# Moving two token tiles' shared units behind the last expert tile, and the late stores to SyncE

**Trace summary.** One profiled execution on the slowest core, in us unless ns is written; L12 is line 12 of the kernel. 1 busy time (PEld: TensorE's weight loads), 2 busy tenths in 40 slices (PEclk: granted clock), 3 DMA queues, 4 the chain that ended last, 5 costly groups with the idle time before them and its releaser, 6 DMA issues.

```text
span 1342.1 us, 25322 instructions
## 1 busy us (share of the span) xinstructions
PE 1111.7 (83%) x7068; PEld 937.9 (70%) x7068; DVE 915.1 (68%) x3877; ACT 576.0 (43%) x1736; POOL 507.2 (38%) x556
## 2 busy tenths in 40 slices
PE   4555577358872999999999999899899999999991
PEld 3555566336662788897889854377677999989991
DVE  5777678858876466775667687868752667656683
ACT  2556655414551122222222246565644445544451
POOL 2200000023666344443444453004762555535551
PEclk9999999998985999999999999989999999999996
DMA  9999991000222444313332080001223454143326
GB/s 213 425 428 428 427 428 50 1 0 1 74 81 83 139 128 128 119 52 114 96 96 81 31 269 1 16 1 53 89 84 100 136 148 134 60 128 108 108 65 195
DMA packets 78347, 178.48 MB, mean 133 GB/s; under 512 B 11736, under 2 KB 51683, under 8 KB 75392
## 3 DMA queue, kind: packets, MB, share of 16 engines
q0 software_dynamic: 20544, 112.80, 21.1%
q1 hardware_dynamic: 51328, 60.92, 16.8%
q10 hardware_dynamic: 6336, 3.15, 0.8%
HBM read 60.91 MB, written 119.08 MB: 134 GB/s over the span
## 4 chain that ended last, share of the span: by engine, by line
PE 62%; DVE 20%; issue 10%; ACT 2%; DMA 2%; POOL 1%; SPq 1%; DVEq 0%; another core or an unknown queue 0%; POOLq 0%; ACTq 0%
PE bank L1667 17%; PE bank L1653 16%; PE bank L1656 6%; PE bank L195 4%; PE bank L1874 3%; PE bank L1881 3%; PE bank L1639 2%; PE bank L1816 2%; DVE bnh L1717 1%; DVE u L180 1%; DVE u L171 1%; PE bank L389 1%; DVE u L166 1%; DVE tokens L1298 1%; DVE bn L1115 1%
## 5 line engine op out<-in xcount | busy, mean ns | idle before, releaser
L1667 PE MATMUL bank<-wide,work 128*128 128x128 f32 x1512 | 216.5, 278 | 1.1 <-DVE work L1589 1.0
L1653 PE MATMUL bank<-work,wide 128*128 128x256 f32 (+3 forms) x994 | 215.3, 330 | 2.2 <-DVE work L1536 1.4
L1667 PEld LDWEIGHTS bank<-wide,work 128*128 128x128 f32 x1512 | 198.1, 191 | 10.5 <-DVE work L1589 4.0
L1610 ACT ACTIVATE work<-bank 128x256 f32<-128x256 f32 (+1 forms) x216 | 82.7, 383 | 263.1 <-PE bank L1656 237.1
L1015 POOL DMA_INDIRECT rows<-tokens,slot x128 | 125.5, 981 | 139.0 <-ACT tokens L1970 47.5
L1653 PEld LDWEIGHTS bank<-work,wide 128*128 128x128 f32 (+1 forms) x994 | 154.1, 186 | 14.7 <-issue 1.8
L1504 POOL DMA_INDIRECT rows<-wide x100 | 105.2, 1052 | 125.4 <-DVE wide L1541 106.2
L195 PE MATMUL bank<-u 63*64 63x2 f32 (+61 forms) x496 | 73.7, 255 | 66.2 <-DVE u L180 65.2
L1525 DVE COPY wide<-wreg 128x1066 f32 (+1 forms) x142 | 100.4, 707 | 24.4 <-issue 20.9
L195 PEld LDWEIGHTS bank<-u 63*64 63x64 f32 (+61 forms) x496 | 64.4, 217 | 71.7 <-DVE u L180 70.4
L1589 DVE TENSOR_TENSOR work<-work,bank 128x256 f32<-128x256 f32 (+1 forms) x216 | 87.8, 417 | 39.1 <-ACT work L1610 35.0
(11 more groups left out here) (443 smaller groups left out, 2431.0 us busy)
## 6 DMA issues: line engine op xcount, KB each, us to landing
rows<-wide POOLq DMA_DIRECT2D x20, 3432.0 KB, 96.9
wide<-rows SPq DMA_DIRECT2D x100, 260.0 KB
wide<-rows SPq DMA_DIRECT2D x88, 130.0 KB
wreg<-in_w SPq DMA_DIRECT2D x1, 4264.0 KB, 25.0
wreg<-in_w SPq DMA_DIRECT2D x1, 4112.0 KB, 14.1
tokens<-in_x SPq DMA_DIRECT2D x2, 2048.0 KB, 20.2
tokens<-plane SPq DMA_DIRECT2D x16, 256.0 KB, 5.3
tokens<-out SPq DMA_DIRECT2D x12, 256.0 KB, 5.7
```

Source lines behind the costliest of these rows:

```text
L1610: A.activation(t["hs"][c][0:w, :], ps[c][0:w, 0:TS], ACT.Silu).then_inc(s("hs"), 1)
L1653: ins = T.matmul(ps[c][0:n, to], w[:, a:a + n], x[:, to], start=True, stop=True)
L1667: ins = T.matmul(ps[4 + j % 2][:, h * P:(h + 1) * P], t["hh"][c][0:n, h * P:(h + 1) * P], w[0:n, at + c * P:at + (c + 1) * P], start=(c == ...
```

**Starting point.**

| | before |
|---|---|
| median of 3 runs | 1347.42 us (1344.51 to 1348.95) |
| profiled execution, its own time | 1343.91 us |
| its span | 1342.1 us |
| TensorE busy, share of the span | 1111.7 us, 83% |
| VectorE / ScalarE / GpSimd busy | 915.1 / 576.0 / 507.2 us |
| mean granted TensorE clock | 0.969 |
| granted clock from 1318 to 1322 us | 0.74 |
| granted clock from 1322 us to the end | 0.50 |
| last matmul ends | 1315.2 us |

**Reference program.**

```
gelu = lambda t: jax.nn.gelu(t, approximate=False)
shared = gelu(x @ W1s + b1s) @ W2s + b2s               # every token, F = 512
rw = jax.nn.softmax(x @ Wr, axis=-1)
topw, topi = jax.lax.top_k(rw, K)                      # K = 2 of E = 8
topw = topw / jnp.sum(topw, axis=-1, keepdims=True)
mask = jnp.sum(jax.nn.one_hot(topi, E, dtype=topw.dtype) * topw[..., None], axis=-2)
h = gelu(jnp.einsum('bsd,edf->bsef', x, W1p) + b1p)
priv = jnp.einsum('bsef,efd->bsed', h, W2p) + b2p
routed = jnp.einsum('bsed,bse->bsd', priv, mask)
x = x + shared + routed                                # x normalised before all of it
```

**Modification.** Units 104 to 111 (tile 13) now run between the lists, and units 112 to 127 (tiles 14 and 15) behind the last expert tile. The stage ahead of the experts has units 0 to 103: five a step for eight steps, then four. It still has 25 steps. The late stores are issued by SyncE, after all late fetches in program order.

```diff
--- before.py
+++ after.py
@@ -1599,6 +1599,13 @@
     past = lambda name, n: FIRST_LAYER[name] * layer + n
     A = nc.scalar
     n_c = CHUNKS[layer]
+
+    def held(begin, end):
+        for n in range(begin, end):
+            shared_act(nc, act, S, t, ps, n)
+            if n % (2 * CH1) == 2 * CH1 - 1:
+                keep_shared(nc, act, S, t, ps, n // (2 * CH1))
+
     for j in range(NT):
         for c in range(n_c):
             n = n_c * j + c
@@ -1618,10 +1625,9 @@
                 else:
                     A.activation(t["hh"][c], ps[c][:, 0:TS], ACT.Gelu, bias=bias[0]).then_inc(s("hh"), 1)
         if layer == 1 and j == LIST - 1:
-            for n in range(AHEAD, UNITS):
-                shared_act(nc, act, S, t, ps, n)
-                if n % (2 * CH1) == 2 * CH1 - 1:
-                    keep_shared(nc, act, S, t, ps, n // (2 * CH1))
+            held(AHEAD, LASTLY)
+    if layer == 1:
+        held(LASTLY, UNITS)
 
 
 def experts_pe(nc, pe, S, t, ps, layer):
@@ -1672,7 +1678,7 @@
 
     if layer == 1:
         pe.wait_ge(S("a1_xsh"), EARLY)
-        pe.wait_ge(S("a1_kept"), TILES - HELD - EARLY)
+        pe.wait_ge(S("a1_kept"), TILES - BETWEEN - BEHIND - EARLY)
     turn_in(0)
     for j in range(NT):
         for c in range(n_c):
@@ -1683,13 +1689,17 @@
         for c in range(1, n_c):
             down(j, c)
         if j + 1 == LIST:
-            if layer == 1 and HELD:
+            if layer == 1:
                 pe.wait_ge(s("ys"), past("ys", LIST - 1))
-                for n in range(AHEAD, UNITS):
+                for n in range(AHEAD, LASTLY):
                     shared_pe(nc, pe, S, t, ps, n)
-                pe.wait_ge(S("a1_kept"), TILES - EARLY)
+                pe.wait_ge(S("a1_kept"), TILES - BEHIND - EARLY)
             keep_warm(nc, t, ps[7], 9 if layer == 0 else 1)
             turn_in(LIST)
+    if layer == 1:
+        pe.wait_ge(s("ys"), past("ys", NT - 1))
+        for n in range(LASTLY, UNITS):
+            shared_pe(nc, pe, S, t, ps, n)
 
 
 def fetch_rows(sp, S, t, result, layer, tiles):
@@ -1828,18 +1838,26 @@
         V.bn_stats(t["bno"][:, 0, T * 6:(T + 1) * 6], t["OUT1"][:, tk]).then_inc(S("bn2_stats"), 1)
 
 
-RATE = 5
+PLACED = TILES + 2
+RATE = 4
+FASTER = 8
 EARLY = 4
-HELD = 1
+BETWEEN = 1
+BEHIND = 2
 UNITS = 2 * CH1 * TILES
-AHEAD = UNITS - 2 * CH1 * HELD
-A1_STEPS = 1 + -(-AHEAD // RATE)
-PLACED = TILES + 2
+AHEAD = UNITS - 2 * CH1 * (BETWEEN + BEHIND)
+LASTLY = UNITS - 2 * CH1 * BEHIND
+A1_STEPS = max(PLACED + 4, 1 + -(-(AHEAD - FASTER) // RATE))
+
+
+def units_by(s):
+
+    return min(AHEAD, max(0, RATE * s + min(s, FASTER)))
 
 
 def units(s):
 
-    return range(max(0, RATE * (s - 1)), min(AHEAD, max(0, RATE * s)))
+    return range(units_by(s - 1), units_by(s))
 
 
 def thirds(s):
@@ -2080,13 +2098,13 @@
         nc.vector.tensor_tensor(xt, xt, pairs(t["x1"][T]), ALU.add).then_inc(S("whole"), 1)
 
 
-def last_store(act, S, t, out):
+def last_store(sp, S, t, out):
 
     for T in LATE:
         qs = slice(T * PAIRS, (T + 1) * PAIRS)
-        act.wait_ge(S("whole"), T - EARLY + 1)
-        act.dma_start(out[:, qs, :], t["X"][:, qs, :]).then_inc(S("stored"), 16)
-    act.wait_ge(S("stored"), 16 * len(LATE))
+        sp.wait_ge(S("whole"), T - EARLY + 1)
+        sp.dma_start(out[:, qs, :], t["X"][:, qs, :]).then_inc(S("stored"), 16)
+    sp.wait_ge(S("stored"), 16 * len(LATE))
 
 
 def build(nc, d, out, tokens_out, scratch):
@@ -2224,6 +2242,7 @@
             sp.dma_start(t["b2p"], d["b2p"]).then_inc(S("b2p_in"), 16)
             experts_sp(nc, sp, S, views[1], routes[1], xs)
             fetch_rows(sp, S, t, out, 1, LATE)
+            last_store(sp, S, t, out)
 
         @block.tensor
         def _(pe):
@@ -2274,7 +2293,6 @@
             batch_norm_act(nc, act, S, t, 2, 1)
             gnn1_act(nc, act, S, t, ps, routes[1])
             experts_act(nc, act, S, views[1], ps, 1)
-            last_store(act, S, t, out)
 
         @block.gpsimd
         def _(pool):
```

**Effect.** About level: a run takes 0.36% less time than it did.

The changed kernel takes 1341.64 us (median of 20 runs, 1336.18 to 1345.66) against 1345.88 us before (20 runs on the same chip, 1339.34 to 1350.81). The ratio is 0.9964 with a 95% interval of 0.9952 to 0.9976: faster by 0.24 to 0.48%, that is by 3.2 to 6.5 us.

The account below looks back on a forecast made before the run. The prediction took TensorE's shared work as the bound, then GpSimd's scatter plus a first fetch. Its terms: 1347.4 - 9.6 (earlier experts) + 2.5 (shared store queue) = 1340.3 us, stated as 1340.5, range 1335.5 to 1345.5.

Parts of the forecast that it names:

- TensorE's shared work paces the stage: Ahead of the experts: TensorE sets the pace, running layer 1's shared feed-forward until 1029.6 us before the first expert transpose.
- 15 us of it go: Stage ahead of the experts: moving sixteen units removes about 15 us of TensorE work, ending it near 1016 to 1020.
- GpSimd's scatter plus one fetch of about 3 us: Start of the experts: new limit, unshortened scatter; no fetch before 1017.83, about 3 us each, so experts start about 1020.7.
- 9.6 us earlier: Start of the experts: they can begin at about 1020.7 us instead of 1030.3, 9.6 us less.
- count in part: Steps 9 to 16: half the removed work leaves here, counting partly since VectorE and ScalarE pace these steps too.
- the two tiles at the end are hidden: End of kernel: two tiles cost TensorE 15 us, hidden by late fetches that begin 5 us after the last expert tile.
- way to slower: First expert tiles and end: idle TensorE's halved clock gives back 5 us, serial stores cost 7, ending at 1350; slower 0.06.
- 2.5 us for fetches and stores sharing SyncE's queue: End of kernel: fetches and stores share SyncE's queue, stores last; 6.3 MB take 18.2 to 23 us, 2.5 us more.

**Why the prediction was right in its sum and wrong in two of its terms.**

All marks here count from the first activation of the layer-1 stage, since identical code ahead of it took 863.6 to 873.6 us in eight traces. A unit is an eighth of a token tile's shared feed-forward, the first list is the first 36 of the 72 expert tiles, and the tail runs from the last expert matmul to the end. Spans from the stage's start are of one trace each.

**The main cause.** The kernel became 3.2 to 6.5 us faster (1345.88 to 1341.64 us, ratio 0.9964) because the expert tiles start 8.6 us earlier: their first transpose comes at 155.31 us instead of 163.91 (the kernel before, traced again; 166.71 in its first trace). They wait for the chain of GpSimd's scatter and the first fetch now, and no longer for TensorE's shared work. Then 2.7 us are given back by TensorE's half clock in the first expert tiles (first list of 36 tiles 149.45 us against 146.72), and 0.5 us in the tail (27.61 against 27.12; with the stores moved alone it was 28.39). From the stage's start to the end that makes 469.78 us instead of 475.17, 5.4 us less, inside what was timed. Measured in later rounds, each beside the kernel before on its chip, four variants of the changed kernel had medians 9.2 to 10.4 us under before (ratios 0.9933 to 0.9941), one of them with a trace that repeats the changed one to 0.5 us; why the medians part by more than the traces stays open. The prediction was 6.9 us less than the first median of before (1347.42 to 1340.5 us).

**What held.** The prediction said that TensorE's shared work paces the stage, that 15 us of it go and bring TensorE's end forward by 10 to 14, and that the start of the experts then falls to GpSimd's scatter plus one fetch of about 3 us, 9.6 us earlier. The first fetch is issued at 152.34 us before and 152.54 after, unmoved, and the transpose follows 2.77 us behind it. TensorE is done with the shared work at 153.14 us instead of 163.19, 10.0 us earlier. In the changed kernel the last scatter is issued at 1021.23 us of the trace, lands 2.76 us later, SyncE fetches at 1024.16, and the transpose starts at 1026.93, released by the fetch; before, the chain that ended last ran through TensorE's shared matmuls up to 0.72 us before the transpose. With the same 104 units ahead of the experts done 5 us sooner (five a step for sixteen steps instead of eight) TensorE waited 6.49 us and the transpose moved by 0.63 us. So the limit is shown. The 9.6 us themselves were 1 us too many: they were read from the first trace of before, where 12.49 us pass from the first fetch to the transpose, and in the repeat it is 11.57. It also said that units taken from steps 9 to 16 of the stage's 25 would count in part. They did: putting eight back there cost 2.6 us of TensorE's time instead of 7.34. With four units a step TensorE stands 9.1 us waiting for VectorE's routing chain, and with five 3.5, so most of the eight units fill waits. And it said that the two tiles at the end are hidden: their last result is finished at 1329.1 us of the trace, with the additions of fetched rows running on to 1332.8.

**What missed: the clock.** The prediction had the half clock only in its way to slower, at 5 us, and left it out of the sum. It does happen, at 2.7 us: TensorE waits 2.17 us for the first fetch, the granted clock goes from 1.00 to 0.50 (2.4 to 1.2 GHz) between 1027.0 and 1027.5 us, and eight matmuls take 3.75 us instead of 1.97. With dummy matmuls put into that wait the clock stayed at 1.00, the first list took 146.76 us and the whole from the stage's start 467.52 us. The Trainium skill, on the page "TensorE: Matmul & The Clock Gate" in the section "HAM oscillation — how this bites in real kernels", describes a wait for a DMA between two stretches of matmuls after which the next stretch starts at the low clock. This trace agrees, with the 3.75 us for eight matmuls; the wait in the page's example is about 3 to 5 us, here it was 2.17 us.

**What was mis-sized: the stores.** The prediction took 2.5 us for fetches and stores sharing SyncE's queue. It measured 0.5 us between the second trace of before and that of after, and 1.3 us with the stores moved alone (28.39 against 27.12); other variants with the stores on SyncE had tails of 27.76 to 28.47 us. So it costs 0.5 to 1.4 us. The term was taken between all 6.3 MB at 346 GB/s and all of it at 270, a rate read over the first microseconds of the fetches. In the changed kernel the stores by themselves moved 344 GB/s on one queue, as much as two queues together had before (346); the fetches' part is slower, but at 289 to 297 GB/s. With the stores moved alone they went at 308 to 328 GB/s from 1340 to 1348 us, and there the tail is longer. The Trainium skill, on the page "DMA: Bandwidth & Descriptors" in the section "Queues, rings and completion order", says that the queues of SyncE and ScalarE are rings on the same 16 DMA engines; the 344 and 346 GB/s agree with that. With the stores put back on ScalarE behind its two shared tiles the tail was 28.01 us: no gain from the second queue shows there.

**Where the two terms went.** 9.6 was foreseen for what is 8.6 by the repeated trace, 0 for a clock loss of 2.7, 2.5 for a tail of 0.5. The 2.7 us left out and the 2.0 too many for the tail nearly cancel, and that is luck. The sum was 1.5 us off against repeated traces and 2.7 us against the difference of the medians.

**What the first pair of traces would have misled to.** The difference of that pair from the stage's start is 8.7 us, because the first trace of before had a stage 2.8 us longer than the other two of that program. And the second tile behind the experts, which looks like half of the gain, brings none that shows: with one tile behind, TensorE worked on past the issue of the first fetch, the transpose came 1.16 us later, the clock held, and the kernel took 468.70 us from the stage's start, 1.1 us less than with two. The medians cannot decide between one and two (ratio 0.9940 with an interval of 0.9907 to 0.9973 against 0.9964).

**What to carry to other kernels.**

When work is taken from the engine that paces a stage, find the next limit first, and take only as much as brings the engine to it: here the first tile moved was worth its full 7.4 us, and the second bought 1.2 us of start and cost 3 us of clock. Work that fills waits for another engine costs less where it stands (here 2.6 us for units of 7.34), so move units from where TensorE has nothing else. Where traces of one program differ by microseconds ahead of the change, compare from a mark behind that part, and trace the old kernel twice.

**What was not expected of the hardware.**

In both traces of the changed stage TensorE's clock fell right behind a wait of 2.17 or 2.22 us and a short transpose, or within the wait of 0.68 us that followed; it held where dummy matmuls left waits of 0.77 and 0.68 us. The granted clock also fell inside the steps with four units, in the changed kernel to 0.83 in the windows 940 to 950 and 970 to 980 us, where no single wait of the counting matmuls for VectorE was longer than 2.4 us. With five units in these steps it was 1.00 from 930 to 990 us, in two traces of two. And the part of the kernel ahead of the change, of the same program in all eight traces, ended anywhere from 863.6 to 873.6 us; the first trace of before and that of after part by 7 us between 300 and 450 us, where TensorE's clock dips at different places (320 to 340 us: 0.91 and 0.81).
